# A causal attention megakernel: unmasked key blocks added up on GpSimd for the softmax sums, and the maximum pass allowed two groups ahead

## What was changed

The sums matmuls of chunk 1's four unmasked key blocks in the first attention go. GpSimd adds these four blocks of `probs` into a new buffer `total`, head by head (three additions of 128x512 for each head), and one sums matmul of `total` for each head follows the sums of the first masked block. A slot of `probs` is written again only when both the values matmul and the addition have read it. The `Plan` may place the maximum pass of a group up to two groups ahead of the score pass, in both attentions, where it was one.

```diff
+AHEAD = 2
+ADDS = CB - 1
+
+def is_added(g, q):
+    c, kb, _ = QUAD_LIST[q]
+    return g < FIRST2 and kb < CB * c
+
+def adds_before(g, q, h):
+    _, kb, _ = QUAD_LIST[q]
+    return GROUP * (ADDS * g + max(kb, 1) - 1) + h + 1
...
-        if g < ALL and g <= score_g + 1 and g in self.loaded:
+        if g < ALL and g <= score_g + AHEAD and g in self.loaded:
             found.append((max(tile, self.loaded[g]), 0 if self.dve < self.pe + 1200 else 2.5, "max", 0))
...
-        slot = self.used[n - PROBS] if n >= PROBS else 0.0
+        slot = max(self.used[n - PROBS], self.added.get(n - PROBS, 0.0)) if n >= PROBS else 0.0
...
+        if is_added(g, q) and kb:
+            self.pool = max(self.pool, done) + 1060
+            self.added[n] = self.pool + 60
+            if kb == 1:
+                self.added[n - 1] = self.added[n]
...
-        if g < FIRST2:
+        if g < FIRST2 and not is_added(g, q):
             done = self.on_pe(2 * (BANK - off) * 0.885, 0, True)
             self.add("sums", g, q)
+            if c and kb == CB:
+                done = self.on_pe(2 * BANK * 0.885, self.added[self.value - 1], True)
+                self.add("total", g, q)
...
+        total = sb("total", [P, GROUP, BANK], F32, both)
...
+            def add_up(s):
+                q, h = s.what
+                _, kb, _ = QUAD_LIST[q]
+                at = GROUP * ((QUADS * s.g + q) % PROBS) + h
+                first = GROUP * ((QUADS * s.g + q - 1) % PROBS) + h
+                if kb == 1:
+                    if h == 0 and s.g:
+                        pool.wait_ge(summed, s.g)
+                    other = probs[:, first, :]
+                else:
+                    pool.wait_ge(added, adds_before(s.g, q - 1, h))
+                    other = total[:, h, :]
+                pool.sem_inc(mask_turn, 1)
+                pool.wait_ge(probs_ready, s.unit + 1)
+                pool.tensor_tensor(total[:, h, :], probs[:, at, :], other, ALU.add).then_inc(added, 1)
+
             for s in PLAN.steps:
+                if s.kind == "score" and is_added(s.g, s.what[0]) and QUAD_LIST[s.what[0]][1]:
+                    add_up(s)
...
                 if h == 0 and quad >= PROBS:
                     act.wait_ge(quad_done, quad - PROBS + 1)
+                    if is_added(*divmod(quad - PROBS, QUADS)):
+                        act.wait_ge(added, adds_before(*divmod(quad - PROBS, QUADS), GROUP - 1))
...
-                if s.g >= FIRST2:
+                if s.g >= FIRST2 or is_added(s.g, s.what):
                     last.then_inc(quad_done, 1)
...
-                                     start=kb == 0, stop=True, skip_group_check=True)
+                                     start=kb == CB * c, stop=True, skip_group_check=True)
                 last.then_inc(quad_done, 1)
+
+            def sums_of_total(s):
+                pe.wait_ge(added, adds_before(s.g, s.what - 1, GROUP - 1))
+                for h in range(GROUP):
+                    last = pe.matmul(sum_ps[LATENT * h:LATENT * (h + 1), :], ones[:, 0:LATENT], total[:, h, :],
+                                     start=False, stop=True, skip_group_check=True)
+                last.then_inc(summed, 1)
```

More of the change, by code:

```diff
@@ L133, in __init__ @@
         self.loaded, self.rows_in = {}, {}
-        self.used, self.exps, self.chunk_at = {}, {}, 0.0
+        self.used, self.exps, self.added, self.chunk_at = {}, {}, {}, 0.0
         self.sums_gone, self.flips, self.flipped = False, 0, 0.0
@@ L410, in place_max @@
             self.special.append((self.dve + 60, "rows", g, None))
-            if 2 <= g + 1 < FIRST2 and g + 1 not in self.loaded:
-                raise AssertionError
             if g == 0:
@@ L602, in build @@
         inverse_ready, widened = sem("inverse_ready"), sem("widened")
+        added, summed = sem("added"), sem("summed")
         x1_ready, x1_stored, rescale_ready, h_ready = sem("x1_ready"), sem("x1_stored"), sem("rescale_ready"), sem("h_ready")
@@ L1243, in _ @@
                     sums(s)
+                elif s.kind == "total":
+                    sums_of_total(s)
                 elif s.kind == "flip" or s.kind == "turn":
```

## The program it belongs to

```python
# B, L, D = 4, 1024, 128; H, HD = 16, 64; LD = 32
x = L0_attn_x_bld
x = x + _layernorm(_L0_attn_ref(_layernorm(x), Wq, Wkv_down, Wk_up, Wv_up, Wout))
x = x + _layernorm(_L0_ffn_ref(_layernorm(x), ...))   # second attention: 16 heads of 8; then 8 experts, top 2

def _L0_attn_ref(x_bld, Wq, Wkv_down, Wk_up, Wv_up, Wout):
    q_blhd = jnp.einsum('bld,dhk->blhk', x_bld, Wq)
    latent_bll = jnp.einsum('bld,dc->blc', x_bld, Wkv_down)
    k_blhd = jnp.einsum('blc,chk->blhk', latent_bll, Wk_up)
    v_blhd = jnp.einsum('blc,chk->blhk', latent_bll, Wv_up)
    attn = jnp.einsum('bqhd,bkhd->bhqk', q_blhd, k_blhd) / jnp.sqrt(64.0)
    attn = softmax(jnp.where(causal mask, attn, neg_inf), axis=-1)
    y_blhd = jnp.einsum('bhqk,bkhd->bqhd', attn, v_blhd)
    return jnp.einsum('bqhd,hdo->bqo', y_blhd, Wout)
```

## Baseline

| | before |
|---|---|
| median of 3 runs | 1811.76 us (1807.65 to 1814.9) |
| profiled execution, its own time | 1810.96 us |
| profiled execution, span | 1809.2 us |
| TensorE (PE) matmul busy | 1561.8 us, 86% |
| VectorE (DVE) busy | 1170.5 us, 65% |
| ScalarE (ACT) busy | 817.9 us, 45% |
| GpSimd (POOL) busy | 358.2 us, 20% |
| TensorE sums in the first attention (L1132) busy | 159.1 us |

### One profiled run, no edit

How to read it: one execution, slowest core, us unless ns; L and a number is a source line. 1 busy time by engine, 2 the same in 40 slices (tenths; PEclk the granted TensorE clock), 3 DMA queues, 4 the chain that set the end, 5 groups by cost and what they waited for, 6 DMA issues and landing times. The chain is left out here.

```text
span 1809.2 us, 28224 instructions
## 1 busy us (share of the span) xinstructions
PE 1561.8 (86%) x9809; PEld 900.5 (50%) x9809; DVE 1170.5 (65%) x3512; ACT 817.9 (45%) x1857; POOL 358.2 (20%) x469
## 2 busy tenths in 40 slices
PE   4789999999999999999999998999999999439930
PEld 3444554545454445555455555554555554328820
DVE  3674666758568566776667878787878873413326
ACT  1125455354435445354554654565544637013312
POOL 1001111012111211013220131122114104035532
PEclk9769999999999999999998998899988989569975
DMA  3311111112112021210111124011101000014441
GB/s 82 70 36 33 31 37 34 25 36 82 36 37 48 2 83 36 48 37 33 53 24 31 35 107 166 19 31 31 26 15 49 20 2 13 21 39 125 118 106 47
DMA packets 69416, 86.18 MB, mean 48 GB/s; under 512 B 12955, under 2 KB 54954, under 8 KB 68761
## 3 DMA queue, kind: packets, MB, share of 16 engines
q1 hardware_dynamic: 65176, 79.07, 16.6%
q0 software_dynamic: 4096, 5.30, 0.9%
HBM read 31.72 MB, written 29.43 MB: 34 GB/s over the span
## 5 line engine op out<-in xcount | busy, mean ns | idle before, releaser
L1462 DVE CUSTOM_DVE_ANT_0 tile_ps<-tile_ps,late_key 128x128 f32<-128x128 f32 (+7 forms) x1024 | 757.5, 782 | 307.2 <-PE tile_ps L1087 302.5
L914 ACT ACTIVATE probs<-score_ps 128x512 f32<-128x512 f32 (+3 forms) x1536 | 671.6, 494 | 613.8 <-PE score_ps L1106 602.5
L699 POOL TENSOR_SCALAR_AFFINE_SELECT probs<-probs 128x512 f32<-128x512 f32 x256 | 166.2, 650 | 976.5 <-ACT probs L914 976.2
L1106 PE MATMUL score_ps<-stack,latent 98*128 98x512 f32 (+2 forms) x768 | 268.5, 403 | 23.9 <-ACT probs L914 17.1
L1087 PE MATMUL tile_ps<-stack,q_all 96*128 96x512 f32 (+2 forms) x768 | 241.8, 406 | 19.2 <-DVE max_of L1462 18.0
L1087 PE MATMUL tile_ps<-latent,stack 96*128 96x512 f32 (+2 forms) x768 | 231.4, 394 | 13.9 <-DVE max_of L1462 9.2
L1106 PE MATMUL score_ps<-q_all,stack 104*128 104x512 f32 (+2 forms) x768 | 233.7, 389 | 2.4 <-ACT probs L914 2.1
L1087 PEld LDWEIGHTS tile_ps<-stack,q_all 96*128 96x128 f32 x768 | 134.2, 206 | 138.5 <-DVE max_of L1462 92.3
L1106 PEld LDWEIGHTS score_ps<-stack,latent 98*128 98x128 f32 x768 | 136.6, 189 | 133.4 <-ACT probs L914 68.5
L1087 PEld LDWEIGHTS tile_ps<-latent,stack 96*128 96x128 f32 x768 | 125.5, 198 | 119.6 <-DVE max_of L1462 89.2
L1106 PEld LDWEIGHTS score_ps<-q_all,stack 104*128 104x128 f32 x768 | 138.7, 200 | 78.3 <-ACT probs L914 56.0
(11 more groups left out here) (164 smaller groups left out, 1214.7 us busy)
## 6 DMA issues: line engine op xcount, KB each, us to landing
stack<-q_high SPq DMA_DIRECT2D x128, 128.0 KB
stack<-q_low SPq DMA_DIRECT2D x64, 128.0 KB
q_all<-q_scratch SPq DMA_DIRECT2D x48, 128.0 KB
stack<-k_scratch SPq DMA_DIRECT2D x192, 32.0 KB
expert_in<-slots_in SPq DMA_DIRECT2D x8, 516.0 KB, 5.7
q_scratch<-products SPq DMA_DIRECT2D x8, 512.0 KB, 3.1
slots_in<-attended SPq DMA_DIRECT2D x2, 2048.0 KB, 10.7
token_out<-attended SPq DMA_DIRECT2D x2, 2048.0 KB, 18.6
```

The costliest lines, as they stand in the source:

```text
L699: pool.affine_select(out=part, in_=part, compare_op=ALU.is_ge, fill=0.0, base=0, pattern=[[0, GROUP], [1, P]], channel_multiplier=-1).then ...
L914: act.activation(probs[:, GROUP * (quad % PROBS) + h, off:], score_ps[:, s.bank, off:], ACT.Exp, scale=KDIM ** -0.5 if s.g < FIRST2 else H ...
L1106: pe.matmul(bank_at(s)[:, start:], keys_of(s.g, h, ROWS2, slice(P * kb, P * (kb + 1))), queries_of(s.g, h, ROWS2, slice(BANK * c + start, ...
L1462: ins = dve.tensor_tensor_reduce(row, row, late_key[:, SEQ - keys:], 1.0, MASKED, ALU.add, ALU.max, max_of[:, h, qb:qb + 1])
```

## Forecast, written ahead of the run

The prediction took TensorE to bound the first attention: 1811.8 us, less 42 for the removed sums matmuls, plus 6 for waits, zero for the second attention, gives 1776 us, 80% between 1757 and 1799.

## On the chip

New time over old: 1.0163, so slower.

| | before | after |
|---|---|---|
| median | 1812.88 us (1807.65 to 1814.9) | 1842.86 us (1834.26 to 1850.65) |
| ratio to before, 95% interval | | 1.0163 (1.0137 to 1.0189) |
| profiled execution, span | 1809.2 us | 1832.5 us |
| start to the last sums matmul of the first attention | 921.8 us | 964.8 us |
| TensorE without a matmul, 120 us to that point | 39.3 us | 85.4 us |

The kernel is 1.6% slower. Fewer matmuls run, but the first attention ends 43 us later. With two groups ahead more of the second attention's maximum passes lie before that point (84 matmul records against 57), so the ends of the first attention compare only between kernels with the same order.

What follows compares the result with a forecast made beforehand.

Steps and rivals of the forecast that it cites:

- TensorE sets the pace of the first attention, and the removed sums are worth 42 us: First attention: TensorE busy 95 of 100 us; 48 fewer sums quads at 0.88 us each take 42 us off.
- I allow 6 us lost in such waits: First attention, 16 groups: TensorE waiting for additions before a probs slot or the total, and for masks queued behind; 6 us.
- The masks, which wait in GpSimd's queue behind the additions: First attention, GpSimd: masks of 0.65 us queue behind the additions; covered by the 6 us allowed for waits.
- An addition costs what the product does, 1.047 us: First attention, GpSimd: 192 additions, each priced as its product of the same shape, 1.047 us, about 201 us in all.
- The second group ahead gives TensorE material and costs nothing: First attention: the second group ahead gives TensorE maximum passes to bridge the additions; no cost of its own was counted.
- the second attention, which was counted at zero: Second attention: freer order may fill gaps or leave too little filler for the last groups; counted as zero.
- The way to the other side: First attention: additions slower than the product, or TensorE standing 3 us at each of 16 groups, 48 us: 1818 us.
- slower by over 0.5%: Whole kernel: the outcome of being slower than before by over 0.5%, given a chance of 0.07.

## Review

### Why the prediction was wrong

The prediction was 1776 us, faster; the kernel took 1842.9 us, 1.6% slower. It had four terms.

**TensorE sets the pace of the first attention, and the removed sums are worth 42 us: right.** It was worked out as 48 quads at 0.88 us between starts. With the additions on GpSimd cut to a write of one element and one group ahead, the kernel took 0.9757 (0.9706 to 0.9808) of the time before, which is 44 us less (0.0243 x 1813; 35 to 53 by the interval), and the granted clock in the first attention stayed at 1.00.

**"I allow 6 us lost in such waits": the step that failed.** It priced what GpSimd's additions cost TensorE, as waits for the additions and for the masks behind them. With one group ahead and real additions the ratio is 1.0060 (1.0042 to 1.0077); against 0.9757 without them they cost 0.030 x 1813 = 55 us. With two groups ahead it is 1.0163 against 0.9801, 66 us. This is the main cause of the outcome: 192 additions that occupy GpSimd for 240 us cost more than the 48 quads of matmuls they replace. They do it by way of VectorE. In the profiles of that last pair, which differ in the additions alone, the first attention is 50.0 us longer: 37.4 us in which TensorE stands, 12.6 us in which the same matmuls run at a lower clock. TensorE's waits for VectorE grew from 9.3 to 49.2 us, as much as its idle time, and VectorE was busy 50 us longer with the same operations; in the pair with one group ahead the waits for VectorE grew from 9.7 to 45.1 us and TensorE's idle time by 34.1. The prediction looked for the loss at the waits on the additions (the total, a free slot of probs) and took it that TensorE could bridge them. By the trace of the changed kernel it did; no such wait is among its waits. What was not in the sum were the other users of what an addition occupies:

- VectorE. An operation of VectorE that met additions was held, at worst until the run of additions was over: a 128x1024 product of two SBUF operands took 9.75 us for 1.22, a TENSOR_SCALAR of 128x8 took 3.65 us for 0.17. VectorE works in order, so the maxima behind it were late, and TensorE waited 47.4 us for them where it had waited 6.2. The Trainium skill, "SBUF — State Buffer", section "Who interferes with whom", says that GpSimd shares a pair of ports with VectorE and that a VectorE instruction with two SBUF inputs contends with a GpSimd instruction that reads SBUF; its summary of rules adds that the second one to issue is blocked until the first finishes. The traces agree: in the midst of GpSimd writes in the additions' place the same product took 1.22 us. They show two outcomes that the page doesn't tell apart: in the changed kernel the product was blocked not by one addition but by all eight of a back-to-back run, while with one group ahead it took 1.74 to 2.21 us and held additions up in turn, to 2.27 us. What decides between the two no run here shows.
- The masks, which wait in GpSimd's queue behind the additions. This was named in the prediction and given next to nothing. In the changed kernel it cost little (1.1 us of TensorE's waits), so there the prediction was right; with writes of 1.30 us in the place of the additions it cost 11.3 us, as VectorE's delays shrank, and the time stayed at 1.0150 (1.0118 to 1.0182).
- The clock. It was taken as 1.00 throughout. After TensorE stood for 8.13 us it was granted 0.50 (1.2 GHz) for a time; the mean over the first attention fell to 0.94. One long stall isn't needed for that: with the writes TensorE's longest wait was 3.0 us and the mean was 0.94 as well. In the kernel before, TensorE's waits for other engines past 120 us were 0.5 us at the longest, and the clock was 1.00.

The writes, which leave two-input operations of VectorE alone, gave the time of the additions. With the reads gone, a GpSimd that was occupied some 13% longer was still enough for as large a loss, and the waits that grew were those for masks and for exponentials (14.1 us for 7.6). So taking away VectorE's contention with the reads did not by itself bring the time back. What the reads alone cost in the changed kernel stays open: VectorE's TENSOR_SCALARs were stretched by the writes as well (xn<-x_rows 1301 ns in the mean for 361), and the writes held GpSimd longer than the additions.

**An addition costs what the product does, 1.047 us: wrong.** It took 1.276 us, 245 us for the 201 forecast when 192 of them are added up (240 us of GpSimd's time, as their ends overlap). Planning it at 1.40 us instead of 1.06 changed nothing (ratio 1.0139, 1.0081 to 1.0196), so the order laid down for too short an addition isn't the cause; what a faster addition would have saved was not tried. The Trainium skill, "GPSIMD Engine Reference", section 3.1, gives 4497 ns for an addition of 2048 elements a partition; a quarter of it, 1.12 us, is an estimate that also lies under what the trace shows.

**The second group ahead gives TensorE material and costs nothing: wrong.** Alone it made the kernel 0.40% slower (0.19% to 0.61%), 7 us: 12 maximum passes were placed at the edge of their load and waited 23.4 us in all for the queries. With the additions cut to one element it turned 0.9757 into 0.9801, 8 us. Beside real additions it is dearer, since 1.0060 became 1.0163, 19 us. So the outcome adds up, by these ratios, to 44 us less for the removed matmuls, 8 us more for the second group ahead and 66 us more for the additions: 30 us slower. What it does to the second attention, which was counted at zero, the runs don't separate, since part of that attention's maximum passes moves forward. What makes it dearer beside the additions was not tried by itself; the longest waits of TensorE for VectorE are 8.1 us with two groups ahead and 3.6 us with one.

The way to the other side that the prediction named was additions slower than the product, or TensorE standing for them, 1818 us; slower by over 0.5% had a chance of 0.07. Its direction was right, and the additions did run slower, but TensorE didn't stand for them: the path through VectorE was in no rival. VectorE was busy 62 to 73 of 100 us, and the kernel before has VectorE operations of two SBUF operands in that stretch, so it was a rival that could have been named.

### What to carry to other kernels

Work moved to an idle GpSimd is not free because its own consumers are never late. Before it is moved, list VectorE's operations with two SBUF operands and the TENSOR_SCALARs in that stretch, and everything that queues behind the new work on GpSimd. Here a back-to-back run held one such operation for its whole length, and at best they took turns. A kernel that keeps TensorE at the full clock has more to lose from one wait of several us than the wait itself. The cheap test is the one that settled this case: keep every wait and signal, and shrink the moved operation to one element.

### What the runs showed of the hardware

- A run of back-to-back GpSimd additions (128x512, SBUF to SBUF) held a VectorE operation until its end, 9.75 us for an operation of 1.22 us, and a TENSOR_SCALAR of eight elements a partition for 3.65 us.
- In the run with one group ahead the same VectorE operation took 1.74 to 2.21 us beside additions, and additions were held as well, 2.27 us for 1.28.
- GpSimd memsets held VectorE's TENSOR_SCALARs (up to 1.47 us for 0.34) but hardly its two-input product: 1.22 us in the midst of four memsets, as before, and 1.34 us at most.
- A float32 addition on GpSimd took 1.276 us for 128x512, a product of the same size with a broadcast operand 1.047 us.
- The granted clock fell from 1.00 to 0.50 after TensorE had stood for some us, and was still 0.50 for 5.4 us after it had taken up work again.
